# VectorE takes the lower part of the pair two ahead after the fourth weighted sum of a pair, instead of between the third and the fourth

## The chip, the cores and the metric

One core of a Trainium2 chip runs the kernel. Its engines work from queues of their own: TensorE (PE; its weight loads are PEld), VectorE (DVE), ScalarE (ACT), GpSimd (POOL) and SyncE (SP), which issues the transfers. The metric is the time of one execution on the device, in microseconds (us).

## What is computed

Of the reference, this matters. There are 16 sequences, each with 30 stored frames of 256 channels and 22x22 = 484 pixels, and one test frame. Per sequence and stored frame:

```python
tr = tr / jnp.sqrt(jnp.einsum('bij,bij->bj', tr, tr))[:, None, :]     # unit length along the channels
te = te / jnp.sqrt(jnp.einsum('bij,bij->bj', te, te))[:, None, :]
sim = jnp.einsum('bij,bik->bjk', te, tr)                              # 484 x 484 for each frame
p = jax.nn.softmax(softmax_temp * sim, axis=3)
pmt_down = jnp.einsum('mnij,mnj->mni', p, labels_down).reshape(nmem, nseq, wf, hf)
```

The 30 maps of a sequence are then enlarged to 88x88, and the result is made of their mean and their standard deviation.

## The kernel before, in words

**Pairs, tiles and slots.** A pair is one stored frame of one sequence; there are 480. The loop `slots()` (line 202) is written out for 60 pairs, that is two sequences, and a loop of 8 turns goes round it on each engine. In a sequence a pair has a slot s from 0 to 29, which is i = s // 6 and u = s % 6. The scores of a pair are made in four tiles t = 0 to 3, each 121 test pixels by 484 stored pixels. Six banks of PSUM hold six tiles, so TensorE can be at most six tiles ahead of what VectorE has finished.

**A pair on its way.**
- SyncE loads the frame and, later, a row of factors (the inverse lengths) and a row of labels, each spread over the partitions.
- ScalarE squares the frame (`square`, line 363), GpSimd adds the two halves of the squares (`add`, line 458, 128x484). TensorE sums them over the channels for six frames at a time (`norm`, line 714), and VectorE makes inverse roots of them in 11 small steps (`inverse_root`, lines 562 to 581). These steps stand behind the weighted sums of the slots with u = 3, 4 and 5: one behind each of t = 0 to 3, and three in u = 5.
- GpSimd multiplies frame and factors (`scale`, line 464, 128x968), three pairs ahead. ScalarE rounds the product to its upper part (`round_up`, line 370), two pairs ahead, and **VectorE takes the lower part: product less upper part** (`take_rest`, line 585, 128x968, also two pairs ahead). Both of its inputs lie in SBUF.
- TensorE makes a tile by six matmuls (`scores`, line 730). Tile 0 of a pair waits for the pair's lower part (semaphore `rest`, line 726), and each tile for its bank, that is for the weighted sum of the tile six before it (semaphore `summed`, line 727).
- ScalarE takes the exponential of a tile in its bank, with the sum along the row (`exps`, line 382). VectorE multiplies the tile by the labels and sums (`weigh`, the weighted sum, line 611); it reads PSUM and one row of labels in SBUF.

**The order by hand on ScalarE, per pair** (lines 411 to 430): exponential 0, square of a later frame, exponentials 1 and 2, rounding of the pair two ahead, exponential 3.

**The order by hand on VectorE, per pair** (lines 668 to 690):

```python
for t in range(JT):
    if guarded:
        lower(q, s, t)
    weigh(q, s, par, t)
    if t == 2:
        take_rest(q + ROUND, s + ROUND)
    if u >= 3 and (u - 3) * JT + t < RSQ:
        inverse_root(n2 * (TWO // U) + (s // U + 2), (u - 3) * JT + t)
```

Behind these four stand, in a few slots, works of the whole sequence: `finish` behind slot 1, `sum_up` behind slot 13, **`scale_test` twice behind each of the slots 16 and 17** (line 592: the test frame of the next sequence times its factors, 128x242 each, with inputs in SBUF), `invert` behind slot 20 and `add_labels` behind slot 24. The branch `guarded` is for high temperatures; the given one does not take it.

**The order by hand on GpSimd, per pair** (lines 528 to 550): `add` of the pair 16 ahead, `scale` of the pair three ahead, then small works in a few slots. In slot 16 these are three small products of 88x92 (`weigh` of GpSimd, line 494), in slot 17 two more of them and a sum (line 500), in slot 18 two sums.

**Who waits for the lower part.** TensorE's tile 0 of that pair, two pairs later (line 726), and GpSimd's `scale` three pairs on, for the buffer of the product (line 463). No transfer waits for it, and `take_rest` issues none.

In the text, w0 to w3 are a pair's four weighted sums, R is `take_rest` in a slot (for the pair two slots on), and r0 to r10 are the steps of the inverse root.

Of the kernel before, what the change touches and what calls it, by code (L numbers as in the profile page):

```python
# [88 lines left out]
def build(nc, x, labels, test_feat, train_feats, temp, c_up, c_along, out):  # L89
    with ExitStack() as ctx:  # L90
# [111 lines left out]
        def slots():  # L202
            for s in range(TWO):
                yield s, s // NMEM, s % NMEM // U, s % U
# [356 lines left out]
        def _(dve):  # L561
            def inverse_root(b, step):

                done = b * RSQ + step
                bits = root_r[:, :].bitcast(I32)
                if step == 0:
                    dve.wait_ge(normed, b + 1)
                    dve.tensor_scalar(bits, n_sum.bitcast(I32), 1, None, ALU.arith_shift_right).then_inc(root, 1)
                    return
                dve.wait_ge(root, done)  # L570
                if step == 1:
                    dve.tensor_scalar(bits, bits, -1.0, float(MAGIC), ALU.mult, ALU.add).then_inc(root, 1)  # L572
                elif step % 3 == 2:
                    dve.tensor_tensor(n_y, n_sum, root_r[:, :], ALU.mult).then_inc(root, 1)  # L574
                elif step % 3 == 0:
                    dve.scalar_tensor_tensor(out=n_z, in0=n_y, scalar=-0.5, in1=root_r[:, :], op0=ALU.mult, op1=ALU.mult).then_inc(root, 1)  # L576
                else:
                    if step == RSQ - 1 and not (isinstance(b, int) and b == 0):
                        dve.wait_ge(rk_out, b * 64)
                    dve.scalar_tensor_tensor(out=rk_rows[:, :] if step == RSQ - 1 else root_r[:, :], in0=n_z, scalar=1.5, in1=root_r[:, :],  # L580
                                             op0=ALU.add, op1=ALU.mult).then_inc(root, 1)

            def take_rest(q, s):
                dve.wait_ge(rounded, q + 1)
                dve.tensor_tensor(lo[s % PART], tsc[s % TSC], hi[s % PART].bitcast(F32), ALU.subtract).then_inc(rest, 1)  # L585

            def scale_test(n, c, half):

                if c == 0 and half == 0:
                    dve.wait_ge(te_rkb_in, n * 16 + 16)  # L590
                at = slice(half * (PIX // 2), (half + 1) * (PIX // 2))
                dve.scalar_tensor_tensor(out=te_sc[:, c, at], in0=te_raw[:, c, at], scalar=tempc[:, 0:1], in1=te_rkb[:, at],  # L592
                                         op0=ALU.mult, op1=ALU.mult).then_inc(te_scaled, 1)
# [13 lines left out]
            def weigh(q, s, par, t):  # L607

                dve.wait_ge(exped, q * JT + (t + 1))  # L609
                at = t * NMEM + s % NMEM  # L610
                dve.tensor_tensor_reduce(out=junk[t][:, :], in0=s_bank[(s * JT + t) % BANKS], in1=labb[s % LAB][:, :], scale=1.0, scalar=0.0,  # L611
                                         op0=ALU.mult, op1=ALU.add, accum_out=num[:, par, at:at + 1]).then_inc(summed, 1)

            def lower(q, s, t):
                dve.wait_ge(scored, q * JT + (SCORED0 + t + 1))
                dve.tensor_reduce(tops[:, t:t + 1], s_bank[(s * JT + t) % BANKS], AX.X, ALU.max).then_inc(maxed, 1)
                dve.wait_ge(maxed, q * JT + (t + 1))
                dve.tensor_scalar(lows[:, t:t + 1], tops[:, t:t + 1], -1.0, None, ALU.mult).then_inc(lowered, 1)

            def finish(n, par):  # L620

                done = n * FIN + DIVIDED0
                each = quot[:, :, 0:NMEM]
                dve.wait_ge(summed, n * (NMEM * JT) + SUMMED0)
                dve.reciprocal(rden[:, :], den[:, par, :]).then_inc(divided, 1)
                dve.wait_ge(divided, done + 1)
                dve.wait_ge(quot_out, n * ROUND_DONE + ROUND_DONE)
                dve.scalar_tensor_tensor(out=each, in0=num[:, par, :].rearrange("p (t m) -> p t m", t=JT), scalar=0.25,
                                         in1=rden[:, :].rearrange("p (t m) -> p t m", t=JT), op0=ALU.mult, op1=ALU.mult).then_inc(divided, 1)
                dve.wait_ge(divided, done + 2)  # L630
                dve.tensor_reduce(dsum[:, :], each, AX.X, ALU.add).then_inc(divided, 1)
                dve.wait_ge(divided, done + 3)
                dve.tensor_scalar(quot[:, :, NMEM], dsum[:, :], 1.0 / NMEM, None, ALU.mult).then_inc(divided, 1)
                dve.wait_ge(divided, done + 4)
                dve.tensor_tensor(each, each, quot[:, :, NMEM:SLOT].broadcast_to((JP, JT, NMEM)), ALU.subtract).then_inc(divided, 1)

            def sum_up(n):
                dve.wait_ge(paired, n + 2)
                dve.wait_ge(lined, n + 1)
                dve.tensor_reduce(gram[:, :], prods[:, :, :], AX.X, ALU.add).then_inc(summed_up, 1)  # L640
# [25 lines left out]
            def sequences(guarded):  # L666
                with dve.Fori(0, NSEQ // 2) as n2:
                    for s, par, i, u in slots():
                        q, n = n2 * TWO + s, n2 * 2 + par
                        dve.wait_ge(summed, q * JT + SUMMED0)  # L670
                        dve.wait_ge(labb_in[s % LAB], n2 * (TWO // LAB * 16) + (s // LAB * 16 + 16))
                        for t in range(JT):
                            if guarded:
                                lower(q, s, t)
                            weigh(q, s, par, t)
                            if t == 2:
                                take_rest(q + ROUND, s + ROUND)
                            if u >= 3 and (u - 3) * JT + t < RSQ:
                                inverse_root(n2 * (TWO // U) + (s // U + 2), (u - 3) * JT + t)
                        if i == 0 and u == 1:  # L680
                            finish(n, 1 - par)
                        if i == 2 and u == 1:
                            sum_up(n)
                        if i == 2 and u >= 4:
                            scale_test(n + 1, u - 4, 0)
                            scale_test(n + 1, u - 4, 1)
                        if i == 3 and u == 2:
                            invert(n)
                        if i == 4 and u == 0:
                            add_labels(lab_later, n + 1)  # L690

            either(dve, sequences)
            finish(NSEQ, 1)

# [84 lines left out]
```

## Time and profile before

| | |
|---|---|
| median of 3 runs | 2769.84 us (2768.72 to 2771.37) |
| the profiled execution's own time | 2770.78 us |
| its span in the profile | 2769.0 us |
| granted TensorE clock | 0.996 |
| busy: PE, PEld | 2684.9 us (97%), 2204.8 us (80%) |
| busy: DVE, ACT, POOL | 2470.3 us (89%), 2104.3 us (76%), 1963.1 us (71%) |

The profile is of one execution. A row of the timeline gives the start from the span's begin, the duration, the engine, the line of the kernel and the operation; in brackets stands how long the engine was idle before it and what ended that. Matmuls overlap, so their distance from start to start tells more than their durations.

### The profile page before, as it was taken

The numbers are of one execution on the slowest core, as the hardware profiler recorded it, in microseconds if no ns is written. First come the engines' busy times: TensorE is split into PE (matmuls) and PEld (weight loads), VectorE is DVE, ScalarE is ACT, GpSimd is POOL, SyncE is SP. The second block draws the span as 40 slices with busy tenths as digits, with TensorE's granted clock in tenths as the row PEclk, the third lists the DMA queues.
The fourth block names the chain that finished last, engine by engine and source line by source line (L and its number), as shares of the span: only waits on it lengthen the run. The fifth ranks groups of instructions, "written<-read, shape, count | busy, mean of one in ns | idle before, by whom it ended". The sixth has DMA issues, their size and how long they took to land.

```text
span 2769.0 us, 59766 instructions
## 1 busy us (share of the span) xinstructions
PE 2684.9 (97%) x15694; PEld 2204.8 (80%) x15694; DVE 2470.3 (89%) x5463; ACT 2104.3 (76%) x4887; POOL 1963.1 (71%) x1216
## 2 busy tenths in 40 slices
PE   3999999999999999999999999999999999999996
PEld 2888888888888888888888888888888888888885
DVE  3998998999989998899989989899899998999896
ACT  4777777777777777777777777777777777777775
POOL 5676766767677676776767667676776767777675
PEclk9999999999999999999999999999999999999998
DMA  6766667676666766677666676766667676776764
GB/s 224 195 187 195 176 181 211 181 196 178 187 184 179 194 183 198 177 202 196 188 190 180 185 203 182 197 178 188 181 180 193 187 196 177 198 201 186 194 178 129
DMA packets 245972, 520.08 MB, mean 188 GB/s; under 512 B 40808, under 2 KB 175696, under 8 KB 245561
## 3 DMA queue, kind: packets, MB, share of 16 engines
q1 hardware_dynamic: 245561, 515.55, 66.9%
q8 instruction: 143, 2.34, 0.4%
q14 instruction: 268, 2.20, 0.3%
HBM read 511.93 MB, written 3.51 MB: 186 GB/s over the span
## 4 chain that ended last, share of the span: by engine, by line
PE 85%; issue 6%; DVE 4%; POOL 2%; DMA 1%; ACT 1%; DVEq 0%; SPq 0%; POOLq 0%; ACTq 0%
PE banks L730 81%; PE banks L714 4%; DVE te_both L592 2%; POOL tsc_all L464 1%; DVE junk L611 1%; ACT hi_all L370 1%; DMA labd<-lab_down 1%; DMA raw_all<-L_conv_train_labels 0%; DVE lo_all L585 0%; PE banks L740 0%; DVE banks L576 0%; DMA rkb<-rkd 0%; DVE num L611 0%; ACT banks L382 0%; DVEq L609 0%
## 5 line engine op out<-in xcount | busy, mean ns | idle before, releaser
L382 ACT ACTIVATE banks<-banks 121x484 f32<-121x484 f32 x1920 | 1078.8, 562 | 577.0 <-PE banks L730 573.4
L730 PE MATMUL banks<-hi_all,te_hi 128*121 128x484 f32 x3840 | 1478.3, 385 | 34.9 <-POOL te_lo L474 22.5
L730 PE MATMUL banks<-lo_all,te_hi 128*121 128x484 f32 x3840 | 1471.5, 383 | 0.0
L611 DVE CUSTOM_DVE_ANT_0 junk<-banks,labb 121x484 bf16<-121x484 f32 x1920 | 1231.0, 654 | 180.1 <-ACT banks L382 142.1
L458 POOL TENSOR_TENSOR sumsq<-sq_all 128x484 f32<-128x484 f32 x496 | 627.3, 1265 | 759.4 <-ACT sq_all L363 736.2
L730 PE MATMUL banks<-hi_all,te_lo 128*121 128x484 f32 x3840 | 1152.1, 381 | 0.0
L464 POOL TENSOR_TENSOR tsc_all<-raw_all,rkb 128x968 f32<-128x968 f32 x483 | 1141.9, 2364 | 10.1 <-DMA rkb<-rkd 10.1
L585 DVE TENSOR_TENSOR lo_all<-tsc_all,hi_all 128x968 fp32r<-128x968 f32 x482 | 861.6, 1788 | 57.7 <-ACT hi_all L370 53.4
L730 PEld LDWEIGHTS banks<-hi_all,te_hi 128*121 128x121 f32 x3840 | 700.6, 182 | 199.4 <-issue 44.7
L730 PEld LDWEIGHTS banks<-hi_all,te_lo 128*121 128x121 f32 x3840 | 700.9, 183 | 144.6
L730 PEld LDWEIGHTS banks<-lo_all,te_hi 128*121 128x121 f32 x3840 | 701.0, 183 | 139.1
L363 ACT ACTIVATE sq_all<-raw_all 128x968 f32<-128x968 f32 x496 | 497.9, 1004 | 8.6 <-DMA raw_all<-L_conv_train_feats 8.6
L370 ACT CAST hi_all<-tsc_all 128x968 fp32r<-128x968 f32 x482 | 478.3, 992 | 0.0
L382 ACT ACTIVATION_READ_ACCUMULATOR banks<-banks 121x1 f32 x1920 | 364.3, 190 | 0.0
L611 DVE DVE_READ_ACCUMULATOR2_ANT num<- 121x1 f32 x1920 | 155.6, 81 | 0.0
L592 DVE SCALAR_TENSOR_TENSOR te_both<-te_both,tempc,te_rkb 128x242 f32<-128x242 f32 x68 | 102.3, 1544 | 16.1 <-DMA te_rkb<-rkd 16.1
L714 PE MATMUL banks<-sumsq,hots 128*32 128x121 f32 x3280 | 101.9, 270 | 0.0
L714 PEld LDWEIGHTS banks<-sumsq,hots 128*32 128x32 f32 x3280 | 88.8, 112 | 0.0
L574 DVE TENSOR_TENSOR banks<-banks,root_r 128x121 f32<-128x121 f32 x246 | 69.8, 284 | 0.2
L576 DVE SCALAR_TENSOR_TENSOR banks<-banks,root_r 128x121 f32<-128x121 f32 x246 | 69.3, 282 | 0.2
L572 DVE TENSOR_SCALAR root_r<-root_r 128x121 int32<-128x121 int32 x82 | 58.7, 716 | 0.1
L714 PE MATMUL banks<-sumsq,first 128*32 128x121 f32 x656 | 34.4, 282 | 25.0 <-POOL sumsq L458 25.0
(52 smaller groups left out, 557.3 us busy)
## 6 DMA issues: line engine op xcount, KB each, us to landing
raw_all<-L_conv_train_feats SPq DMA_DIRECT2D x500, 484.0 KB, 7.5
rkb<-rkd SPq DMA_DIRECT2D x484, 242.0 KB, 7.4
labb<-labd SPq DMA_DIRECT2D x482, 228.8 KB
te_both<-L_conv_test_feat SPq DMA_DIRECT2D x17, 484.0 KB, 8.3
te_both<-L_conv_train_labels SPq DMA_DIRECT2D x32, 226.9 KB, 9.5
te_rkb<-rkd SPq DMA_DIRECT2D x17, 242.0 KB, 8.0
rkd<-rk_rows SPq DMA_DIRECT2D x256, 2.8 KB
one<-quotd SPq DMA_DIRECT2D x68, 58.6 KB
```

The source lines that it names most:

```text
L363: act.activation(sq[s % 2], raw[s % RAW], ACT.Square).then_inc(squared, 1)
L370: act.copy(hi[s % PART], tsc[s % TSC]).then_inc(rounded, 1)
L382: act.activation(bank, bank, ACT.Exp, accum_out=column(den, par, s, t)).then_inc(exped, 1)
L458: pool.tensor_tensor(sumsq[:, s % SUM, :], sq[s % 2][:, 0, :], sq[s % 2][:, 1, :], ALU.add).then_inc(added, 1)
L464: pool.tensor_tensor(tsc[s % TSC], raw[s % RAW], rkb[s % RK][:, :].rearrange("p (o k) -> p o k", o=1).broadcast_to((P, CC, PIX)), ALU.mult ...
L574: dve.tensor_tensor(n_y, n_sum, root_r[:, :], ALU.mult).then_inc(root, 1)
L576: dve.scalar_tensor_tensor(out=n_z, in0=n_y, scalar=-0.5, in1=root_r[:, :], op0=ALU.mult, op1=ALU.mult).then_inc(root, 1)
L585: dve.tensor_tensor(lo[s % PART], tsc[s % TSC], hi[s % PART].bitcast(F32), ALU.subtract).then_inc(rest, 1)
L592: dve.scalar_tensor_tensor(out=te_sc[:, c, at], in0=te_raw[:, c, at], scalar=tempc[:, 0:1], in1=te_rkb[:, at], op0=ALU.mult, op1=ALU.mult) ...
L611: dve.tensor_tensor_reduce(out=junk[t][:, :], in0=s_bank[(s * JT + t) % BANKS], in1=labb[s % LAB][:, :], scale=1.0, scalar=0.0, op0=ALU.mu ...
L714: mm = pe.matmul(n_bank[32 * g:32 * g + 32, 0:JP], (first6 if test is None else first7)[:, :] if r == 0 else hots[:, 31 - r:63 - r], te_ss ...
L730: mm = pe.matmul(s_bank[(s * JT + t) % BANKS], te_part(te, par, c, t), part[s % PART][:, c, :], start=(k == 0), stop=(k == 5))
```

## The change

One condition in VectorE's order. R now stands behind w3. A step of the inverse root that stood behind R at t = 2 stands directly behind w2; one at t = 3 stands behind w3 and R.

```diff
                             if guarded:
                                 lower(q, s, t)
                             weigh(q, s, par, t)
-                            if t == 2:
+                            if t == 3:
                                 take_rest(q + ROUND, s + ROUND)
                             if u >= 3 and (u - 3) * JT + t < RSQ:
                                 inverse_root(n2 * (TWO // U) + (s // U + 2), (u - 3) * JT + t)
```

## Rows read from the trace of the kernel before

**Rows 1.** The page, part 4: the chain that ended last, by engine.
```profile
PE 85%; issue 6%; DVE 4%; POOL 2%; DMA 1%; ACT 1%; DVEq 0%; SPq 0%; POOLq 0%; ACTq 0%
```

**Rows 2.** Who waited for whom: us in total, times, longest us.
```profile
DVE lo_all L585 <- ACT hi_all L370: 53.4, 243, 2.0
...
PE banks L730 <- DVE num L611: 9.0, 18, 0.6
...
PE banks L730 <- DVE lo_all L585: 3.0, 16, 0.2
```

**Rows 3.** Timeline, TensorE around slot 19 of one sequence: start us, duration us.
```profile
1000.42 0.60 PE L730 MATMUL banks<-hi_all,te_lo 128*121 128x484 f32 x2
1001.22 0.48 PE L730 MATMUL banks<-hi_all,te_hi 128*121 128x484 f32 x1 [0.19 <-DVE lo_all L585]
...
1003.51 0.60 PE L730 MATMUL banks<-hi_all,te_lo 128*121 128x484 f32 x2
1004.63 0.48 PE L730 MATMUL banks<-hi_all,te_hi 128*121 128x484 f32 x1 [0.52 <-DVE num L611]
1004.95 0.38 PE L730 MATMUL banks<-lo_all,te_hi 128*121 128x484 f32 x1
```

**Rows 4.** Timeline of the same sequence, slots 15 to 17: ScalarE, VectorE and GpSimd.
```profile
983.96 0.56 ACT L382 ACTIVATE banks<-banks 121x484 f32<-121x484 f32 x1 [0.50 <-PE banks L730]
...
984.65 0.66 DVE L611 CUSTOM_DVE_ANT_0 junk<-banks,labb 121x484 bf16<-121x484 f32 x1 [0.35 <-ACT banks L382]
...
989.41 2.27 POOL L464 TENSOR_TENSOR tsc_all<-raw_all,rkb 128x968 f32<-128x968 f32 x1
...
990.66 0.56 ACT L382 ACTIVATE banks<-banks 121x484 f32<-121x484 f32 x1
...
990.80 1.91 DVE L585 TENSOR_TENSOR lo_all<-tsc_all,hi_all 128x968 fp32r<-128x968 f32 x1 [0.18 <-ACT hi_all L370]
...
991.65 1.89 POOL L494 TENSOR_TENSOR terms<-ways,lines 88x92 f32<-88x92 f32 x3
...
993.50 1.22 POOL L458 TENSOR_TENSOR sumsq<-sq_all 128x484 f32<-128x484 f32 x1
...
993.60 3.80 DVE L592 SCALAR_TENSOR_TENSOR te_both<-te_both,tempc,te_rkb 128x242 f32<-128x242 f32 x2
...
994.68 2.45 POOL L464 TENSOR_TENSOR tsc_all<-raw_all,rkb 128x968 f32<-128x968 f32 x1
...
997.33 0.65 DVE L611 CUSTOM_DVE_ANT_0 junk<-banks,labb 121x484 bf16<-121x484 f32 x1
...
998.83 1.24 POOL L458 TENSOR_TENSOR sumsq<-sq_all 128x484 f32<-128x484 f32 x1 [0.57 <-ACT sq_all L363]
...
999.45 1.64 DVE L585 TENSOR_TENSOR lo_all<-tsc_all,hi_all 128x968 fp32r<-128x968 f32 x1
...
1001.78 2.22 DVE L592 SCALAR_TENSOR_TENSOR te_both<-te_both,tempc,te_rkb 128x242 f32<-128x242 f32 x2
```

**Rows 5.** All instructions of one line: min/median/max ns, first and last start.
```profile
L585 DVE TENSOR_TENSOR lo_all<-tsc_all,hi_all x482: 1153/1910/3184, 49.7 to 2744.0; 128x968 fp32r<-128x968 f32 x161
...
L494 POOL TENSOR_TENSOR terms<-ways,lines x85: 340/349/1289, 151.8 to 2763.3; 88x92 f32<-88x92 f32 x85
```

**Rows 6.** Timeline, around slot 3 of another sequence: R for slot 5.
```profile
1256.09 1.16 DVE L585 TENSOR_TENSOR lo_all<-tsc_all,hi_all 128x968 fp32r<-128x968 f32 x1
...
1257.29 1.23 POOL L458 TENSOR_TENSOR sumsq<-sq_all 128x484 f32<-128x484 f32 x1 [1.78 <-DVE lo_all L585]
...
1259.40 0.38 PE L730 MATMUL banks<-hi_all,te_hi 128*121 128x484 f32 x1
```

**Rows 7.** Timeline, the last pair: its last exponential, its R, what follows the loop.
```profile
2743.91 0.57 ACT L382 ACTIVATE banks<-banks 121x484 f32<-121x484 f32 x1
2744.04 1.90 DVE L585 TENSOR_TENSOR lo_all<-tsc_all,hi_all 128x968 fp32r<-128x968 f32 x1 [0.19 <-ACT hi_all L370]
...
2747.66 0.90 DVE L625 RECIPROCAL rden<-den 121x120 f32<-121x120 f32 x1 [0.95 <-DVE num L611]
```

## The prediction

> **What bounds the kernel now.** I read the chain of waits first: 85% of it is TensorE [rows 1]. So a change on VectorE can only remove or add gaps on TensorE, and the start and the end. The list of waits, next, says how often TensorE stood still for VectorE in the loop: some 16 times for a weighted sum and 16 times for a lower part, once in each of the 16 sequences [rows 2]. The timeline of TensorE shows that place: tile 0 and tile 2 of slot 19. Matmuls start 0.22 us apart (two of them fill a row of x2, so the second starts at 1000.64 and at 1003.73). The next ones start at 1001.22, 0.36 late, and at 1004.63, 0.68 late, and after each restart the second matmul comes 0.1 late (1004.63 to 1004.95 is 0.32) [rows 3]. Together 0.36 + 0.68 + 0.2 = 1.24 us per sequence, 16 times: **19.8 us**. That is all that faster VectorE work can give; everything else on TensorE is matmuls at their own pace.
>
> Why VectorE is late there: the timeline of slots 15 to 17 [rows 4]. R and `scale_test` run long when GpSimd is at work. R waited from 990.80, GpSimd's scale ended at 991.68, and R ended at 992.71, 1.03 after it. The first of GpSimd's three small products, issued at 991.65, then waited for R: the three took 1.89, where one alone takes 0.35 [rows 5]. The two scale tests of slot 16 are asked for at 993.60. GpSimd's add had begun at 993.50; the first test got through only after it (994.72), and the second only after the scale (994.68 + 2.45 = 997.13), ending at 997.40. So one instruction at a time has the way to SBUF, and a waiting VectorE instruction goes in between two of GpSimd. The two tests cost 3.8 us, of which they work 0.27 each (997.40 less 997.13). That is the lag which TensorE meets in slot 19.
>
> **The change, part by part.** Nothing is added or removed: 482 R's, the same operands. Two of them stand ahead of the loop and stay.
> - *In an ordinary slot.* R used to be asked for right behind the rounding (it even waited for ScalarE, 53.4 us over 243 times [rows 2]), in the middle of GpSimd's scale. Its median is 1.91, its shortest 1.15 [rows 5]: half of them wait some 0.75 for GpSimd. Behind w3 it is asked for about 1.15 later, since w3 waits for exponential 3, which ScalarE does after the rounding. Then the scale is mostly over, R takes 1.16, and it ends about 0.3 later than now. TensorE needs it more than a slot later, so this costs nothing; the cover is the six banks, and without it each pair would pay the 0.3.
> - *Waits.* R's own wait for the rounding is always met now. Behind w3's wait on exponential 3 stand now R, a root step and the next w0; in a slot where VectorE has caught up, R fills time in which w0 would wait for its exponential anyway. w3 releases its bank earlier, and SyncE's wait for `summed` (label rows) ends earlier. Step r10 comes ahead of w3 and R, so SyncE's transfer of the roots starts sooner. No queue waits for them at the end of the chain: cost and gain nothing.
> - *Slot 16, where it decides.* Exponential 3 ends at 990.66 + 0.56 = 991.22. A weighted sum starts 0.13 behind its exponential (984.52 to 984.65) and the next instruction some 0.58 behind that (997.33 to 999.45 hold three weighted sums and two root steps, 2.12: 0.58 for a sum, 0.19 for a step): w3 at 991.37, R at 991.95. GpSimd's scale is over at 991.68 as before and the first small product ends at about 992.0. R gets in behind the first product or the second, so it ends at 993.0 or 993.35; with r7 (0.19) the first scale test is asked for at 993.15 or 993.47, not at 993.60. GpSimd still has one or two small products left, pushed back by R, until about 993.35 or 993.6, and its add stands behind them. So the first test goes ahead of the add, the second ahead of it too or, at worst, behind the add (1.22) and ahead of the scale. w0 of slot 17 then starts at 994.2 or 995.2, not at 997.33: 2 to 3 us sooner.
> - *Slot 17, where it costs.* R for slot 19 now has r10 and w3 ahead of it: 0.77 later than before. 999.45 - 2.1 + 0.77 = 998.1, or 1 us sooner. It ends by 999.5; TensorE, without the gap, wants it at 1000.86 [rows 3]. First gap gone. The tests of slot 17 then meet GpSimd's add and scale (998.83 before [rows 4]) in one of two orders: w0 of slot 18 starts at about 1001.5, or, if the second test must wait for the scale, at 1003.3 and ends at 1003.9. TensorE wants the bank at 1000.86 + 12 x 0.219 = 1003.49. So the second gap is gone, or about 0.4 + 0.1 of it stays. Per sequence the gain is 0.75 to 1.24; I take 1.24, since two of three orders give it: **-19.8 us**, with -12 as its weak end.
> - *Slot 5, a new gap.* In slot 3, R started at 1256.09, alone, and GpSimd's add began at 1257.29; TensorE took the result at 1259.40 [rows 6]. Now r2 and w3 come ahead of R (0.77), and R of slot 2 pushes GpSimd's work, and with it the root step behind it, by up to 0.5: R is asked for at 1256.9 to 1257.4, right where the add starts. If R is first, it ends at 1258.5: no cost. If the add is first, R ends at 1257.29 + 1.23 + 1.02 = 1259.54, TensorE starts 0.13 later (as 1001.09 to 1001.22 in rows 3 and 4) and loses 0.27 and 0.1: 0.4 x 16 = 6 us. Bounds 0 and +6; a draw, so I take **+3**.
> - *The end.* The last R waited for GpSimd, too. Exponential 3 ends at 2744.48, w3 would end at 2745.2, R 1.16 later at 2746.36; before, w3 ended 0.95 ahead of 2747.66, at 2746.71 [rows 7]. What follows the loop starts **0.35** sooner. The start is not touched.
>
> Sum against the profiled execution: 2770.8 - 19.8 + 3 - 0.35 = 2753.6. The median of the runs stands 0.9 below that execution, so 2753 us.
>
> **A rule against it.** My margins at slot 16 are 0.1 to 0.2 us, and they rest on ends of GpSimd's instructions. Rows first: R ended 1.03 behind such an end at slot 16 and 1.02 behind one at 1000.07 (998.83 + 1.24) [rows 4], so these ends hold to 0.02. The Trainium skill (Perfetto Trace Analysis, section GPSIMD Engine Instruction) says that a GpSimd span in a profile is not to be relied on, only the distance of starts. By that rule the ends could be off by more than my margin, and the slower case below would be as likely as the forecast; the trace of this kernel disagrees.
>
> **The rivals.**
> - *Slower: the tests still miss the port.* If R in slot 16 gets in only after all three small products, at 992.7, it ends at 993.7, behind the start of GpSimd's add; the first test waits for the add, the second for the scale, until 997.6. The point of decision is whether the first test is asked for before about 993.6. Then w0 of slot 17 is 0.3 late, R for slot 19 has 0.77 ahead of it and is asked for at 1000.5, just after GpSimd has begun its next scale (add until 1000.07, scale 2.27 as in 989.41 [rows 4]); R ends at 1002.3 + 1.02 = 1003.3. TensorE starts tile 0 of slot 19 at 1003.45 instead of 1001.22; the gap at tile 2 falls away (1004.63 becomes 1003.45 + 2.73 = 1006.18). Loss 1.55 x 16 = 25 us: **2795**. For it: margins are small. Against it: the first test of slot 16 did get in between add and scale, so VectorE need not wait for GpSimd's whole row. The Trainium skill (SBUF — State Buffer, section Who interferes with whom) has it that whoever issues first holds the shared pair for the whole instruction, and the other fully blocks; read as GpSimd's queued products all going first it gives this case, read instruction by instruction it gives the forecast, and the rows bear out the second.
> - *No change within 0.2%* (5.5 us): the lag goes at slot 16 and comes back at slot 17 and slot 5. The second gap stays (0.5 of 1.24, -12) and the slot-5 gap costs 6, or a further wait of a test behind a scale takes back what is left: **2764 to 2770**.
>
> **How the numbers follow.** Forecast (2749 to 2761): 0.64, since two rows show how a waiting instruction gets in, and either order at slot 16 leads there. No change: 0.17. Slower by over 0.2%: 0.19, nearly all of it the first rival. Low end: the full 19.8 + 0.35 with no new gap is 2749.5 from the median; less the spread of the runs, 2747. High end: no change, plus that spread, 2776. That leaves out the slower case, 0.19 of the chance. 0.2% is also about what a measurement of this kernel can tell from no change.
>
> **What would show it.** R's median falls from 1.91 to about 1.2, and its wait for ScalarE goes. The two scale tests of slot 16 take under 2 us, not 3.8. TensorE's waits for the weighted sum and for the lower part at slot 19 are gone or halved. A new wait for the lower part, if any, is at slot 5. I am wrong if the tests of slot 16 still take 3.8 us, or if R's for slot 19 lie behind a scale.

## The result: slower, and where the time went

The changed kernel takes 2785.83 us (median of 6 runs, 2785.15 to 2791.93); the kernel before took 2769.89 us in the same comparison (6 runs, 2768.72 to 2771.37). The ratio is 1.006, with an interval of 1.0047 to 1.0073: **16 us slower**, where 17 us faster were forecast, and above the upper end of the range. The profiled execution of the changed kernel is the longest of the six: 2791.93 us, span 2790.1 us, which is 21.1 us more than the span before. Granted clock 0.994.

First the page, its busy times and its chain by engine.

```profile
PE 2691.2 (96%) x15694; PEld 2206.9 (79%) x15694; DVE 2264.7 (81%) x5463; ACT 2107.6 (76%) x4887; POOL 1990.7 (71%) x1216
...
PE 86%; DVE 5%; issue 4%; DMA 1%; ACT 1%; POOL 1%; SPq 0%; DVEq 0%; ACTq 0%; POOLq 0%
```

VectorE is busy for 205.6 us less than before (2470.3) with the same 5463 instructions, and the kernel is slower. A VectorE instruction that stands because GpSimd is at work counts as busy, so most of those 205.6 us were standing time that R no longer has: its line sums to 668.9 us, 861.6 before. The chain is still TensorE's [rows 1], so none of this mattered.

Next all instructions of R's line and of the scale tests' line: min/median/max ns, first and last start.

```profile
L585 DVE TENSOR_TENSOR lo_all<-tsc_all,hi_all x482: 1150/1164/3185, 49.6 to 2766.4; 128x968 fp32r<-128x968 f32 x161
...
L592 DVE SCALAR_TENSOR_TENSOR te_both<-te_both,tempc,te_rkb x68: 454/1434/3990, 42.1 to 2702.4; 128x242 f32<-128x242 f32 x68
```

R's median fell from 1910 ns [rows 5] to 1164, as forecast. The longest scale test is the line to notice: 3990 ns now, 2505 before. Where it stands is told below.

Then who waited for whom: us in total, times, longest us.

```profile
DVE junk L611 <- ACT banks L382: 455.8, 784, 2.1
...
PE banks L730 <- DVE lo_all L585: 24.0, 10, 2.4
...
DVE lo_all L585 <- ACT hi_all L370: 2.0, 1, 2.0
...
PE banks L730 <- DVE num L611: 1.5, 7, 0.4
```

Against [rows 2]: R's wait for the rounding is gone (53.4 us to 2.0), and in its place the weighted sums wait longer for exponentials (455.8 us; 142.1 before), which is idle time of an engine off the chain. TensorE waits less often for a weighted sum (7 times, 18 before). But its 16 waits of at most 0.2 us for a lower part have become 10 waits of 2.4. This one line holds the loss.

**One sequence where it happens**: its timeline, VectorE and GpSimd from w3 of slot 16 on, then TensorE's tile 0 of slot 19.

```profile
1508.04 0.66 DVE L611 CUSTOM_DVE_ANT_0 junk<-banks,labb 121x484 bf16<-121x484 f32 x1 [0.59 <-ACT banks L382]
1508.34 1.89 POOL L494 TENSOR_TENSOR terms<-ways,lines 88x92 f32<-88x92 f32 x3
1508.63 1.40 DVE L585 TENSOR_TENSOR lo_all<-tsc_all,hi_all 128x968 fp32r<-128x968 f32 x1
...
1510.14 3.96 DVE L592 SCALAR_TENSOR_TENSOR te_both<-te_both,tempc,te_rkb 128x242 f32<-128x242 f32 x2
1510.19 1.23 POOL L458 TENSOR_TENSOR sumsq<-sq_all 128x484 f32<-128x484 f32 x1
1511.38 2.46 POOL L464 TENSOR_TENSOR tsc_all<-raw_all,rkb 128x968 f32<-128x968 f32 x1
...
1514.03 0.65 DVE L611 CUSTOM_DVE_ANT_0 junk<-banks,labb 121x484 bf16<-121x484 f32 x1
...
1516.70 2.30 POOL L464 TENSOR_TENSOR tsc_all<-raw_all,rkb 128x968 f32<-128x968 f32 x1
1516.92 3.10 DVE L585 TENSOR_TENSOR lo_all<-tsc_all,hi_all 128x968 fp32r<-128x968 f32 x1
...
1520.16 0.47 PE L730 MATMUL banks<-hi_all,te_hi 128*121 128x484 f32 x1 [2.43 <-DVE lo_all L585]
```

The two tests of slot 16 are asked for at 1510.14. GpSimd's add is recorded 0.05 later, and yet the tests take 3.96: the first stands behind the add, the second behind the scale. So w0 of slot 17 starts at 1514.03, and R for slot 19 is asked for at 1516.92, 0.22 after GpSimd began its next scale. It ends at 1516.92 + 3.10 = 1520.02, and TensorE starts 0.14 later, after 2.43 us of idleness (2.59 late, start to start).

**Another sequence of the same execution**, the same view:

```profile
1339.57 0.66 DVE L611 CUSTOM_DVE_ANT_0 junk<-banks,labb 121x484 bf16<-121x484 f32 x1 [0.59 <-ACT banks L382]
1339.85 1.89 POOL L494 TENSOR_TENSOR terms<-ways,lines 88x92 f32<-88x92 f32 x3
...
1340.15 1.37 DVE L585 TENSOR_TENSOR lo_all<-tsc_all,hi_all 128x968 fp32r<-128x968 f32 x1
...
1341.64 1.81 DVE L592 SCALAR_TENSOR_TENSOR te_both<-te_both,tempc,te_rkb 128x242 f32<-128x242 f32 x2
1341.70 1.48 POOL L458 TENSOR_TENSOR sumsq<-sq_all 128x484 f32<-128x484 f32 x1
1343.14 2.47 POOL L464 TENSOR_TENSOR tsc_all<-raw_all,rkb 128x968 f32<-128x968 f32 x1
...
1343.38 0.65 DVE L611 CUSTOM_DVE_ANT_0 junk<-banks,labb 121x484 bf16<-121x484 f32 x1
...
1346.27 1.31 DVE L585 TENSOR_TENSOR lo_all<-tsc_all,hi_all 128x968 fp32r<-128x968 f32 x1
...
1347.74 0.38 PE L730 MATMUL banks<-hi_all,te_hi 128*121 128x484 f32 x1
```

Here the first test goes first, and the add's 1.48 (1.23 above) shows that now GpSimd stood. The second test goes in between add and scale. 1.81 us for both, w0 at 3.81 after w3 rather than 5.99, R at 6.70 rather than 8.88 and ahead of the next add: no wait at slot 19. This is an order that was forecast, the later of the two. What sets the two sequences apart does not show in the recorded starts: the test is asked for 2.07 after w3's start here and 2.10 above, but GpSimd's add moves along, and the distance from the request to the add's start is 0.05 to 0.06 in both.

**The 16 sequences of the profiled execution.** Sequences are counted from 0. In six (1, 3, 7, 9, 11, 13) the order is the second, called good from here on, and the others bad; in eight (all the even ones) it is the first. In 5 and 15, R got in ahead of the second small product and the first test ran free, but the second then stood through the last product, the add and the scale; slot 19 pays as in the first order. Even and odd sequences are the two that the loop's body holds written out, so which engine goes first is not drawn anew in each turn of the loop: one of the two copies loses in all eight turns.

- In the ten bad sequences tile 0 of slot 19 starts 2.45 to 2.61 late and the restart costs 0.1, while the gap at tile 2 falls away: 2.6 + 0.1 - 1.24 = 1.46 us each, +14.6.
- In the six good ones the two gaps of slot 19 [rows 3] are gone, but smaller ones stand in their place: 0.31 at tile 2 of slot 19, 0.18 at tile 0 of slot 20, 0.29 at tile 0 of slot 23, each with a restart of 0.1. That is 1.08 instead of 1.24: **-0.16 us each, -1.0**.
- Slot 5 has a new gap, 0.29 + 0.1, in six sequences: +2.4.

The sum is +16.0. The profiled execution has 21.1, and the rest is TensorE's clock. That the median is +15.9, close to the sum without the clock, shows nothing. The two executions at the median have no trace, but their granted clock is 0.994 as well, against 0.996 in the profiled execution of before. So the clock probably fell there too, and their mix of orders was probably another one. Windows of sequence 5: the gap, what follows it, and later (columns: length, busy us and instructions of PE, PEld, DVE, ACT and POOL, granted clock, DMA share, GB/s).

```profile
1006.00:1009.50 3.50, 1.39 (x7) 0.84 (x5) 3.50 (x5) 2.13 (x5) 3.50 (x3) 1.00 0.22 44
1010.00:1013.30 3.30, 3.30 (x10) 2.61 (x9) 3.30 (x11) 2.01 (x4) 0.30 (x1) 0.50 0.96 280
1014.00:1017.00 3.00, 3.00 (x15) 2.51 (x14) 1.90 (x6) 2.17 (x6) 3.00 (x2) 1.00 1.05 334
```

In the stretch behind the gap the granted clock is 0.50, that is 1.2 GHz instead of 2.4, and 10 matmuls go by where 15 go in the shorter window behind. That happened after four of the ten long gaps (sequences 0, 5, 6, 15). From the start of slot 18 to that of slot 27 TensorE takes 51.7 us before, 51.5 in the good order, 53.2 with the long gap, and 54.6 where the clock falls as well: 1.4 for a fall, 4 x 1.4 = 5.6, and 16.0 + 5.6 = 21.6 against 21.1.

### The profile page after: what moved, and what is told of

It reads as the page before. It is cut to its first block, busy times and chain, and to the rows that moved or that the text cites. A ratio compares the mean times of both kernels' runs of the same rounds, so it can differ in the third digit from the quotient of the medians.

```text
span 2790.1 us, 59766 instructions
## 1 busy us (share of the span) xinstructions
PE 2691.2 (96%) x15694; PEld 2206.9 (79%) x15694; DVE 2264.7 (81%) x5463; ACT 2107.6 (76%) x4887; POOL 1990.7 (71%) x1216
## 4 chain that ended last, share of the span: by engine, by line
PE 86%; DVE 5%; issue 4%; DMA 1%; ACT 1%; POOL 1%; SPq 0%; DVEq 0%; ACTq 0%; POOLq 0%
PE banks L730 82%; PE banks L714 4%; DVE lo_all L585 2%; DVE te_both L592 1%; DVE junk L611 1%; POOL tsc_all L464 1%; ACT banks L382 1%; DMA labd<-lab_down 0%; DMA raw_all<-L_conv_train_labels 0%; DVE inverse L645 0%; ACT hi_all L370 0%; PE banks L740 0%; DVE root_r L572 0%; DVE num L611 0%; DMA rkb<-rkd 0%
## 5 line engine op out<-in xcount | busy, mean ns | idle before, releaser
L611 DVE CUSTOM_DVE_ANT_0 junk<-banks,labb 121x484 bf16<-121x484 f32 x1920 | 1237.4, 655 | 462.4 <-ACT banks L382 455.8
L458 POOL TENSOR_TENSOR sumsq<-sq_all 128x484 f32<-128x484 f32 x496 | 675.3, 1362 | 752.8 <-ACT sq_all L363 726.8
L464 POOL TENSOR_TENSOR tsc_all<-raw_all,rkb 128x968 f32<-128x968 f32 x483 | 1129.9, 2340 | 10.1 <-DMA rkb<-rkd 10.1
L585 DVE TENSOR_TENSOR lo_all<-tsc_all,hi_all 128x968 fp32r<-128x968 f32 x482 | 668.9, 1388 | 2.0 <-ACT hi_all L370 2.0
L592 DVE SCALAR_TENSOR_TENSOR te_both<-te_both,tempc,te_rkb 128x242 f32<-128x242 f32 x68 | 90.9, 1377 | 16.0 <-DMA te_rkb<-rkd 16.0
L572 DVE TENSOR_SCALAR root_r<-root_r 128x121 int32<-128x121 int32 x82 | 65.5, 798 | 0.1
```

The costliest lines, as they stand in the source:

```text
L458: pool.tensor_tensor(sumsq[:, s % SUM, :], sq[s % 2][:, 0, :], sq[s % 2][:, 1, :], ALU.add).then_inc(added, 1)
L464: pool.tensor_tensor(tsc[s % TSC], raw[s % RAW], rkb[s % RK][:, :].rearrange("p (o k) -> p o k", o=1).broadcast_to((P, CC, PIX)), ALU.mult ...
```

## The experiments

The theory from this trace: the whole loss is the long gap at slot 19. It is decided at slot 16, where the first test is asked for within hundredths of a microsecond of the start of GpSimd's add, and carried on at slot 17, where R, now behind w3, is asked for behind the start of a scale. The rivals: the loss comes from R in the ordinary slots (every R ends later, and the weighted sums' wait for exponentials has tripled); or it comes from where R stands in slot 17 alone, whatever the tests of slot 16 do; or the tests have no part in it. Where an expectation uses the letter A, it means this theory of the lost turn; other letters are rivals, in the words that stand with them.

### R late in slot 17 alone, and late everywhere but there

```diff
-                            if t == 2:
+                            if t == (3 if s % NMEM == 17 else 2):
```

> R stands behind w3 in slot 17 alone, in every other slot between w2 and w3 as before. Theory A (the loss is made in slot 17: R for slot 19 comes a root step and a weighted sum later and then lies behind GpSimd's scale): R is asked for at about 1000.2 on the clock of rows 4, just behind the start of a scale at 1000.0, ends about 2.2 us later than before, tile 0 of slot 19 is some 2.6 us late and the gap at tile 2 falls away: +1.4 us in all 16 sequences, 2790 to 2797 us. Rival B (the loss is made in slot 16, where the first scale test misses GpSimd's port because R moved there): slot 16 is as before, so the time stays at 2770, within 5 us.

Measured: 2812.55 us (2811.33 to 2814.18, 4 runs; before 2769.98), ratio 1.0155 [1.0138, 1.0172]. TensorE's wait, from the list of waits:

```profile
PE banks L730 <- DVE lo_all L585: 38.6, 16, 2.4
```

All 16 sequences have the long gap, 2.54 to 2.61. With R at its old place in slot 16 the tests always meet add and scale (3.8 us, [rows 4]), and R in slot 17, 0.77 later, always meets the scale. So one moved R of a sequence's 30 is enough for the long gap, where the tests lose: the mechanism stands, and its price too, 16 x 1.46 = 23. The run is 42 us slower because in its profile the clock falls after 14 of the 16 gaps, for some 1.4 us each (19 us); that part I had not expected.

```diff
-                            if t == 2:
+                            if t == (2 if s % NMEM == 17 else 3):
```

> R stands behind w3 in every slot but 17, where it stands between w2 and w3. Theory A: R for slot 19 is asked for 0.8 us sooner, inside or ahead of GpSimd's add, and ends about 2 us sooner than in the changed kernel; the gap at tile 0 of slot 19 is 0.4 us or none, and the time is 2762 to 2772 us (some 0.4 us per sequence stays at slot 5 or 23). Rival B: slot 16 is as in the changed kernel, so the gap of 2.6 us stays in ten sequences and the time is 2783 to 2792 us.

Measured: 2778.35 us (2776.77 to 2779.73, 8 runs), ratio 1.0029 [1.0019, 1.004]. Its waits:

```profile
PE banks L730 <- DVE num L611: 8.8, 17, 0.6
...
PE banks L730 <- DVE lo_all L585: 1.4, 8, 0.2
```

The long gap is gone, and the two old ones are back [rows 2], the first of them in the eight even sequences only, where the first test loses as in the changed kernel; in the odd ones it wins. But half of the loss is still there: 8.4 us over before. It lies in small gaps at slots 5, 20 and 23, whose R's are those of slots 3, 18 and 21. So the theory was short: slot 17 makes the long gap, and moved R's in other slots cost the rest.

### Those four slots as before

```diff
-                            if t == 2:
+                            if t == (2 if s % NMEM in (3, 17, 18, 21) else 3):
```

> R between w2 and w3 in the slots 3, 17, 18 and 21 (those that feed slots 5, 19, 20 and 23), behind w3 in the others; scale tests in their old places. If what was left of the loss when slot 17 alone was put back (8 us) comes from R for slots 5, 20 and 23, it is gone: 2764 to 2771 us. If it comes from the other 26 slots, it stays: 2776 us or more.

Measured: 2766.7 us (2765.57 to 2767.43, 10 runs; before 2769.86), ratio 0.9989 [0.998, 0.9998]. The waits of TensorE for VectorE are those of the run above (8.8 us over 17 times, 1.4 over 8), and the gaps at slots 5, 20 and 23 are gone. The 2778.35 - 2766.7 = 11.6 us between the two runs are what three R's per sequence cost; that the other 26 per sequence stand behind w3 costs nothing. This rules out the rival of the ordinary slots. The 3 us by which this version beats the kernel before are the gap at tile 0 of slot 19, which is gone in eight sequences: 8 x (0.36 + 0.1) = 3.7.

This run also shows best that the recorded starts do not tell who wins at slot 16. The timeline of the two tests and the add, sequence 2 and then sequence 3 (their w3 start at 487.12 and 654.95):

```profile
489.20 3.98 DVE L592 SCALAR_TENSOR_TENSOR te_both<-te_both,tempc,te_rkb 128x242 f32<-128x242 f32 x2
489.26 1.23 POOL L458 TENSOR_TENSOR sumsq<-sq_all 128x484 f32<-128x484 f32 x1
...
657.03 1.81 DVE L592 SCALAR_TENSOR_TENSOR te_both<-te_both,tempc,te_rkb 128x242 f32<-128x242 f32 x2
657.09 1.48 POOL L458 TENSOR_TENSOR sumsq<-sq_all 128x484 f32<-128x484 f32 x1
```

In both the test is asked for 2.08 after w3 and 0.06 ahead of the add; in sequence 2 it loses, in sequence 3 it wins. So it goes throughout this run, the one with R late everywhere but in slot 17, and the changed kernel: where the request lay 0.05 to 0.06 ahead of the add, the first test lost in all 24 even sequences and won in all 22 odd ones. What in the two written-out copies makes the difference is open.

### The first test 0.2 us sooner, and 0.2 us later

In the changed kernel the root step r7 stands ahead of slot 16's first test; put behind the two tests, it lets them be asked for 0.2 sooner:

```diff
-                            if u >= 3 and (u - 3) * JT + t < RSQ:
+                            if u >= 3 and (u - 3) * JT + t < RSQ and not (s % NMEM == 16 and t == 3):
                                 inverse_root(n2 * (TWO // U) + (s // U + 2), (u - 3) * JT + t)
...
                             scale_test(n + 1, u - 4, 0)
                             scale_test(n + 1, u - 4, 1)
+                            if u == 4:
+                                inverse_root(n2 * (TWO // U) + (s // U + 2), 7)
```

> The changed kernel with one step of the inverse root (r7, in slot 16) put behind the two scale tests of that slot, so that the first test is asked for 0.2 us sooner. Theory A (which engine gets the port at slot 16 is settled by less than 0.1 us, and that settles whether R for slot 19 lies behind a scale): the test now comes clearly ahead of GpSimd's add in every sequence, no sequence has the gap of 2.6 us at tile 0 of slot 19, and what stays are the small gaps of the six good sequences (1.1 us): 2766 to 2773 us. Rival C (GpSimd's own next instruction goes first once it is ready, whenever VectorE asked): ten sequences keep the 2.6 us, 2784 to 2792 us.

Measured: 2772.84 us (2767.71 to 2778.18, 10 runs; before 2769.86), ratio 1.0013 [1.0003, 1.0022]. Among the waits of the profiled execution (2768.30 us) no line is left of TensorE for R; for weighted sums there is this one (the kernel's lines lie two lower):

```profile
PE banks L732 <- DVE num L611: 0.9, 3, 0.4
```

All 16 sequences of that execution have the good order, with the first test asked for 0.25 ahead of the add, and each still has the small gaps of 0.27, 0.17 and 0.30. So the good order everywhere gives 2768.30 in that execution, 2.5 us below the execution of before, and not the 17 that I had forecast for it. But it is the second shortest of ten, and the ten spread over 10.5 us. Five of the longer ones have a granted clock of 0.995, which none of the 21 executions of the kernel before beside them has (0.996 or 0.990 to 0.991), so some of them may hold long gaps again. They have no trace, and what they do is open.

Now r8 ahead of the tests, which asks for them 0.2 later:

```diff
-                            if u >= 3 and (u - 3) * JT + t < RSQ:
+                            if u >= 3 and (u - 3) * JT + t < RSQ and not (s % NMEM == 17 and t == 0):
                                 inverse_root(n2 * (TWO // U) + (s // U + 2), (u - 3) * JT + t)
...
+                            if u == 4:
+                                inverse_root(n2 * (TWO // U) + (s // U + 2), 8)
                             scale_test(n + 1, u - 4, 0)
                             scale_test(n + 1, u - 4, 1)
```

> The counterpart of the run with one step last: the changed kernel with step r8 of the inverse root taken from slot 17 and put ahead of the two scale tests of slot 16, so that the first test is asked for 0.2 us later, behind the start of GpSimd's add. Theory A: the first test waits for the add and the second for the scale in all 16 sequences, R for slot 19 lies behind the next scale, and tile 0 of slot 19 is 2.4 to 2.6 us late everywhere: +1.46 us in 16 sequences and, where the granted clock falls behind the gap, another 1.3 us: 2790 to 2815 us. Rival D (the mix of ten and six sequences has nothing to do with the moment of asking): the mix stays, 2783 to 2790 us.

Measured: 2812.87 us (2811.68 to 2814.41, 4 runs; before 2770.19), ratio 1.0157 [1.0141, 1.0172]. The timeline of one sequence:

```profile
324.03 1.22 POOL L458 TENSOR_TENSOR sumsq<-sq_all 128x484 f32<-128x484 f32 x1
...
324.28 3.65 DVE L592 SCALAR_TENSOR_TENSOR te_both<-te_both,tempc,te_rkb 128x242 f32<-128x242 f32 x2
...
330.53 2.25 POOL L464 TENSOR_TENSOR tsc_all<-raw_all,rkb 128x968 f32<-128x968 f32 x1
...
330.57 3.24 DVE L585 TENSOR_TENSOR lo_all<-tsc_all,hi_all 128x968 fp32r<-128x968 f32 x1
```

The first test comes 0.25 behind the add's start, both take 3.65 together, and R is asked for 0.04 behind the scale's start. That is the order of 14 sequences. In 2 and 14, R got in ahead of the second small product, the first test was asked for 0.05 ahead of the add and stood through add and scale all the same (3.79). All 16 sequences have a gap of 2.3 to 2.6 at slot 19, and the clock falls after 11 of them. A step of 0.2 us, of no weight by itself, moves the median by 40 us. In the profiled executions, earlier makes every sequence good and later every one bad; in the changed kernel the request falls between, and six are good. The theory of the lost turn is shown from both sides, and the rival that R's place in slot 17 alone does it falls: with r7 behind the tests R stands at the same place and no profiled sequence has the long gap.

### The tests spread over four slots

One test behind each of the slots 15 to 18, instead of two behind 16 and two behind 17, first in the changed kernel, then in the kernel before (same edit, `t == 2`):

```diff
-                        if i == 2 and u >= 4:
-                            scale_test(n + 1, u - 4, 0)
-                            scale_test(n + 1, u - 4, 1)
+                        if 15 <= s % NMEM < 19:
+                            k = s % NMEM - 15
+                            scale_test(n + 1, k // 2, k % 2)
```

> R behind w3 in all slots as in the changed kernel, and the four scale tests of a sequence stand one behind each of the slots 15, 16, 17 and 18, not two behind 16 and two behind 17. If the lag that TensorE meets at slot 19 is made by pairs of scale tests that lie behind GpSimd's add and scale, a single test finds the gap behind R and before GpSimd's add: no gap at slot 19, 1.2 us less than before per sequence, 2750 to 2757 us. If each test waits for a whole GpSimd instruction all the same (1.2 to 2.3 us each), the lag only comes later: 2765 us or more.

Measured: 2813.47 us (2812.48 to 2814.64, 4 runs; before 2769.98), ratio 1.0158 [1.0141, 1.0175].

> R between w2 and w3 as before, the four scale tests one behind each of the slots 15 to 18. R still waits for GpSimd's scale (1.9 us each), so VectorE's work in these slots is some 5.3 to 6.5 us against TensorE's 5.26: a part of the lag should stay, 2755 to 2768 us. If the order of R has no share once the tests are spread, the time is that of the other kernel with spread tests.

Measured: 2807.11 us (2806.88 to 2807.4, 4 runs), ratio 1.0134 [1.0117, 1.0151].

Both expectations failed. In the first, the tests run nearly free (median 515 ns, 1434 in the changed kernel) and the gaps of slot 19 are gone, but the last test now stands behind slot 18. The rounding of the test frame and GpSimd's product from it come later, GpSimd's row moves on by that much, and R for slot 23 is asked for behind the start of a scale. From the timeline:

```profile
1036.29 2.26 POOL L464 TENSOR_TENSOR tsc_all<-raw_all,rkb 128x968 f32<-128x968 f32 x1
1036.38 3.19 DVE L585 TENSOR_TENSOR lo_all<-tsc_all,hi_all 128x968 fp32r<-128x968 f32 x1
...
1039.70 0.76 PE L730 MATMUL banks<-hi_all,te_hi 128*121 128x484 f32 x1 [2.45 <-DVE lo_all L585]
```

It is the same pattern, R up to 0.09 us after a scale's start, four slots on, in all 16 sequences, and again with falls of the clock, after 12 of the gaps. In the second, five smaller gaps stand in each sequence, the largest some 1.7 at tile 0 of slot 23, and the clock stays at 0.996. Spreading the tests did not do away with the meeting; it moved it.

### The tests where GpSimd is idle

All four tests go behind slot 14, in the kernel before and in the changed one:

```diff
-                        if i == 2 and u >= 4:
-                            scale_test(n + 1, u - 4, 0)
-                            scale_test(n + 1, u - 4, 1)
+                        if s % NMEM == 14:
+                            for k in range(4):
+                                scale_test(n + 1, k // 2, k % 2)
```

> The kernel before, its four scale tests moved behind slot 14, where VectorE waits for TensorE's norms and GpSimd has nothing to do from 979.1 to 983.0 on the clock of rows 4. If the whole of TensorE's gaps at slot 19 comes from scale tests that wait for GpSimd, they take 0.3 to 0.5 us each here and the gaps of 1.24 us go in all 16 sequences: 2749 to 2753 us. If a VectorE lag comes back from somewhere else: 2760 us or more.

Measured: **2748.57 us** (2748.44 to 2750.37, 5 runs; before 2769.86), ratio 0.9925 [0.9911, 0.9938], the best version of the study. The timeline behind a slot 14:

```profile
970.85 2.27 POOL L464 TENSOR_TENSOR tsc_all<-raw_all,rkb 128x968 f32<-128x968 f32 x1
...
974.64 1.60 DVE L592 SCALAR_TENSOR_TENSOR te_both<-te_both,tempc,te_rkb 128x242 f32<-128x242 f32 x4
...
976.97 1.23 POOL L458 TENSOR_TENSOR sumsq<-sq_all 128x484 f32<-128x484 f32 x1 [3.85 <-ACT sq_all L363]
```

GpSimd waits 3.85 us for ScalarE there, and the four tests take 1.60 together, where two took 3.80 [rows 4]. No gap of slot 19 is left in any sequence. The gain, 21.3 us, is close to the 19.8 that the prediction read as all that faster VectorE work can give: that reading was right, only the edit was not one that earns it.

> The changed kernel, R behind w3 in every slot, with the four scale tests behind slot 14. If the order of R costs through the scale tests alone, the time is that of the kernel before with tests at 14 (about 2750 us). If it has a price of its own at slots 5, 20 and 23, where R now follows a weighted sum that was late or a GpSimd instruction, some 0.4 us stay in each place: 2754 to 2764 us.

Measured: 2753.97 us (2752.56 to 2765.37, 5 runs), ratio 0.9947 [0.9934, 0.9961]. With the tests away from GpSimd the changed order costs 5 us against the old order with the same tests, where it costs 16 with the tests at slots 16 and 17: the tests have their part in the loss. The profiled execution is the longest of the five, 11 us above the median; it has seven waits of some 1.8 us at tile 0 of slot 21, and slot 5's gap in five sequences. The timeline of one of the seven:

```profile
1508.39 6.82 DVE L585 TENSOR_TENSOR lo_all<-tsc_all,hi_all 128x968 fp32r<-128x968 f32 x1
1508.41 2.33 POOL L474 TENSOR_TENSOR te_lo<-te_both,te_hi 128x968 fp32r<-128x968 f32 x1
1510.68 1.25 POOL L458 TENSOR_TENSOR sumsq<-sq_all 128x484 f32<-128x484 f32 x1
1511.86 2.33 POOL L464 TENSOR_TENSOR tsc_all<-raw_all,rkb 128x968 f32<-128x968 f32 x1
...
1515.34 0.48 PE L730 MATMUL banks<-hi_all,te_hi 128*121 128x484 f32 x1 [1.77 <-DVE lo_all L585]
```

R is asked for 0.02 ahead of GpSimd's product of the test frame, and stands through three instructions of GpSimd: 1511.86 + 2.33 = 1514.19, and 1.02 later it ends. In another sequence of the same execution R wins with a distance of 0.01, and GpSimd's product is the one that stands (3.28 instead of 2.33):

```profile
1341.08 1.16 DVE L585 TENSOR_TENSOR lo_all<-tsc_all,hi_all 128x968 fp32r<-128x968 f32 x1
1341.09 3.28 POOL L474 TENSOR_TENSOR te_lo<-te_both,te_hi 128x968 fp32r<-128x968 f32 x1
```

Here, too, R wins in all eight odd sequences and loses in the even ones: in seven it gets in behind three instructions of GpSimd, in one behind the product.

With R at its old place in slots 3 and 19, whose R's are for slots 5 and 21:

```diff
-                            if t == 3:
+                            if t == (2 if s % NMEM in (3, 19) else 3):
```

> The four scale tests behind slot 14, R behind w3 in all slots but 3 and 19, where it stands between w2 and w3. What the changed order still cost with the tests at 14 is seen at two places alone: slot 5 (R of slot 3, 0.4 us in five sequences) and slot 21 (R of slot 19, asked for within 0.02 us of GpSimd's product for the test frame, 1.8 us in seven sequences). If that is all, both go and the time is that of the kernel before with tests at 14: 2747 to 2751 us, with the runs close together. If the order has another price: 2753 us or more.

Measured: 2750.5 us (2749.62 to 2751.23, 5 runs; before 2770.19), ratio 0.993 [0.9917, 0.9944], within the interval of the best version. The gaps of slots 5 and 21 are gone. So where the moved R's meet nothing, the order that the change makes is neither better nor worse than the old one, although VectorE's busy time differs by 249 us between these two runs (2196.4 and 2445.8).

## Why the prediction was wrong

- **What bounds the kernel, and the 19.8 us**: right. TensorE's gaps at slot 19 are all that VectorE holds back; without them the kernel gains 21.3.
- **Ordinary slots**: right that R falls to 1.16 and that this changes nothing by itself (26 moved R's of 30 cost nothing). Of the waits, R's own for the rounding went as stated.
- **Slot 16, the failing step.** VectorE's times came out as forecast in 14 sequences: R behind w3 gets in behind the second small product (the later of the two orders given) and ends 1.96 to 1.98 after w3's start, forecast 1.98; the first test is asked for 2.08 to 2.10 after it, forecast 2.10 (993.47 less 991.37). To the hundredth that is luck, since the sums as written give other times: 991.22 and 0.13 put w3 at 991.35, and 993.35 and r7's 0.19 put the test at 993.54. What failed is the next sentence, "So the first test goes ahead of the add, the second ahead of it too or, at worst, behind the add". I took being asked for ahead of GpSimd's start as enough, with the add from about 993.6. The add started 2.13 to 2.16 after w3, that is at 993.50 to 993.53; the margin of 0.13 was 0.05 to 0.06, and with it eight sequences lost the turn and six won it. In two more, R won a turn more than in the others and the second test stood through three instructions of GpSimd, against "a waiting VectorE instruction goes in between two of GpSimd". That sentence rested on two rows [rows 4]; before the change no R and no test stood through more than one instruction of GpSimd, so that profile did not contradict it; it could not show what happens at a margin that it does not hold. The Trainium skill (SBUF — State Buffer, section Who interferes with whom) says that the order of issue decides who blocks; by the recorded starts that does not hold here at hundredths of a microsecond. That the other then fully blocks, which the prediction took from the same section of the Trainium skill, is said there of VectorE's two-port modes; of VectorE instructions with two SBUF inputs, such as R and the tests, it is said that they contend with GpSimd instructions that read SBUF. In the rows such an instruction does stand until GpSimd's ends: R's end came 1.02 to 1.03 after it.
- **Slot 17, and the rival that came.** Once the test loses, all goes as the first rival worked it out: R behind the scale, tile 0 of slot 19 later by 1.46 net (1.55 forecast), the second gap gone. But the door was another: its condition, R behind all three small products, came in no sequence, and its point of decision, "asked for before about 993.6", did not decide, since the eight that lost had asked at 991.37 + 2.10 = 993.47. It was given 0.19, and its 2795 was for all 16 sequences without a fall of the clock; in the profiled execution ten had the gap. In these ten both signs of being wrong that the prediction named were there: the two tests of slot 16 took 3.96 us or more, and R for slot 19 lay behind a scale.
- **The second error, in size**: even in the good order the forecast gain of 1.24 per sequence was 0.16. "So the second gap is gone, or about 0.4 + 0.1 of it stays": 0.31 + 0.1 stayed. But the R's of slots 18 and 21 were never worked out; I stopped at slot 19 and did not ask what is late next. They cost 0.18 + 0.1 and 0.29 + 0.1. The execution with 16 good sequences (r7 behind the tests) took 2768.30, so the forecast was 15 us off even on its own branch. Its low bound has a slip of its own: 2769.84 less 19.8 and 0.35 is 2749.7, not 2749.5.
- **Slot 5**: the size of a gap was right (0.29 + 0.1, forecast 0.27 + 0.1). That six of 16 sequences have it, +2.4 where +3 stood, is luck: the +3 was the middle of two bounds.
- **The end**: -0.35 did not come. R did end where forecast (2766.41 + 1.16 = 2767.57, that is 2.46 behind the start of the last exponential; forecast 2.45). But what follows the loop did not start sooner:

```profile
2765.11 0.57 ACT L382 ACTIVATE banks<-banks 121x484 f32<-121x484 f32 x1
...
2766.41 1.16 DVE L585 TENSOR_TENSOR lo_all<-tsc_all,hi_all 128x968 fp32r<-128x968 f32 x1
...
2768.89 0.90 DVE L625 RECIPROCAL rden<-den 121x120 f32<-121x120 f32 x1 [1.31 <-issue]
```

This is the timeline of the last pair in the changed kernel, 3.78 from the exponential to the reciprocal; 3.75 before [rows 7]. The idle time in front of it grew from 0.95 to 1.31, so R's end was not what it waited for; what it was is open.

- **The rule on GpSimd's spans** (Perfetto Trace Analysis, section GPSIMD Engine Instruction, of the Trainium skill), which I set aside, would have put the slower case level with the forecast. The ends held: R ends 1.02 to 1.03 behind the end of the instruction that it stood behind, in the changed kernel as before (1516.70 + 2.30 + 1.02 = 1520.02). The doubt of my margins that the prediction drew from it was right for another reason: not the ends, but who goes first at such a margin.

## What to carry to other kernels

Where two engines share a way to memory and both run fixed orders, work out how far apart their requests lie. At a few hundredths of a microsecond the recorded starts did not tell who goes first: one written-out copy of the loop lost and the other won, turn after turn, so both sides must be priced. A quarter of a microsecond was enough in the traces here. Follow the moved instruction to every place where it meets the other engine, beyond the one where the gap was, since a lag that is cured in one slot was met again one to four slots on. Where executions of one kernel spread, one trace shows one mix of orders and not the median's. Short work that needs the shared way belongs where the other engine waits for something: here four tests in one idle stretch gave 21 us, and the reordering gave a loss.

## What the runs showed of the hardware

- **The edge.** The first test recorded 0.05 to 0.06 us ahead of the start of GpSimd's add lost in 26 cases and won in 22 (changed kernel, R late everywhere but in slot 17, four slots as before, and two sequences with r8 ahead of the tests). 0.25 ahead won in 16 of 16 (r7 behind the tests, profiled execution), and 0.25 behind lost in 14 of 14 (r8 ahead of them). All the losses at 0.05 to 0.06 are in even sequences and all the wins in odd ones.
- **Losing more than one turn.** An instruction of VectorE that lost stood through up to three instructions of GpSimd in a row (6.82 us where it takes 1.16). In the kernel before none stood through more than one. When it gets in behind the first and when only behind the third is not settled by these runs.
- **The clock after a short gap.** After gaps of 2.3 to 2.7 us in a stretch of matmuls without other gaps of note, the granted clock of the stretch behind fell to 0.50 in 4 of 10 cases (changed kernel), 14 of 16 (R late in slot 17 alone), 11 of 16 (first test later) and 12 of 16 (tests spread in the changed kernel). After the gaps of up to 1.8 us in the other traces (the largest with the tests spread in the kernel before and with the tests behind slot 14 in the changed one) it did not. A fall costs 1.3 to 1.5 us, so that a long gap costs nearly double. What decides between falling and not, after gaps of the same length, is open.
- **Busy is not work.** VectorE's busy time fell by 206 us in the slower kernel and differs by 249 us between two equal ones; standing behind GpSimd is booked as busy.
